# P times V over the 128 keys that straddle the tile edge, with two 64-row corrections in two PSUM banks

## The chip, the cores and the metric

The kernel runs on the 8 cores of one Trainium2 chip. Each core does its own 256 of the 2 x 1024 tokens and exchanges nothing with the others. The time is device microseconds of the slowest core for one launch.

## What is computed

A transformer block with adaptive layer norm, in float32: modulation from `c`, sliding-window attention (window 128, 32 query heads, 8 key-value heads of 128), and a gated feed-forward part.

```python
mod = (_silu(L0_c) @ L0_wmod).reshape(L0_c.shape[0], 6, 1, -1)
h = _layernorm(x, axis=-1) * (1 + ca) + sa
x = x + ga * _L0_attn_ref(h, L0_attn_wq, L0_attn_wk, L0_attn_wv, L0_attn_wo)
h = _layernorm(x, axis=-1) * (1 + cb) + sb
x = x + gb * _L0_ffn_ref(h, L0_ffn_w12, L0_ffn_b12, L0_ffn_w3, L0_ffn_b3)
...
qg = q.reshape(B, S, N_KV_HEADS, G, HEAD_DIM)
scores = jnp.einsum('bqhgd,bshd->bhgqs', qg, k) * sm_scale
allowed = (j <= i) & (j > i - SLIDING_WINDOW)
attn = jax.nn.softmax(jnp.where(allowed[None, None, None], scores, neg), axis=-1)
out = jnp.einsum('bhgqs,bshd->bqhgd', attn, v).reshape(B, S, N_Q_HEADS * HEAD_DIM)
```

## The kernel before

**Tiles and units.** A core holds three tiles of 128 tokens: tile 0 the 128 tokens before its own, tiles 1 and 2 its own (`TILES`, `TOK`). Attention runs in 16 units (`ORDER`): a unit is one key-value head and one tile t of 128 queries, with the four query heads of that key-value head. A query sees the 128 keys up to itself, so a unit's keys lie in tiles t and t+1. The scores come in four blocks of 32 queries times 4 heads, 160 keys each; `merge` (L861) folds them to 128 columns: column c stands for key c of tile t+1 where the query reaches it, and for key c of tile t elsewhere. The softmax runs on the folded columns.

**Two-part numbers.** Products are float32 in three passes of the form `float32r`: high times high, high times low, low times high (`mm3`, L325 to L327). For each operand ACT casts the high part and DVE subtracts it for the low part: `result_hi`/`result_lo` for the result of P times V, `p_hi`/`p_lo` for P, `split` on both engines for the weights.

**P times V** (`p_times_v`, L394) multiplies all of P with the V rows of tile 1, and the P values under a mask (`mask` on POOL, `pm`) with the difference of V between the other tile and tile 1. Both go to the bank `pAv` with 512 columns (4 heads x 128 queries), six products a unit. The V differences are projected from differences of the tokens (`d32`, `dT`), so `vS` has V of tile 1 and two differences.

**The order.** Each engine has its own queue in program order, written out by hand; semaphores tie them. For unit u PE issues scores (L390), transposes of the normalised P of unit u-1 (L414, bank `pTr`), the projection jobs of `SLOT_JOBS[u]` (`project`: Q, K or V), output projections of `OUTS_OF[u]` (`out_proj`, 12 products of 512 columns), and P times V: up to u = 6 that of unit u-1 at the slot's end, from u = 8 that of unit u-2 behind the scores (`LATE`). A stretch from one unit's scores to the next is called a slot. The next scores wait for the exponentials of this unit (`u_exp`, L657). ACT and DVE go through a slot in a like order: result of P times V, copy of P, one weight split, the first job's copies (`swap` for Q and K: two of 64 partitions), exponentials, further splits, normalisation. After the 16th unit PE does the remaining P times V and projections, the second layer norm's transposes (`second_trans`, L506), the bias by a 2-row product (`up_bias`, L520), and the feed-forward part.

**DMA.** SP loads 46 weight pieces of 512 KB in order into five stages; each load waits for the split of the piece five before. A split writes into a ring of nine places and waits until the piece nine before is used up (`w_free`). ACT issues 16 loads for the late modulation (`load_late`), which DVE multiplies in (`MOD_SLOTS`).

## Time and profile before

| | |
|---|---|
| median of 2 runs | 221.28 us (220.85 to 221.71) |
| the profiled execution | 220.86 us |
| span of core 2 in it (the slowest; all cores: 214.2 to 219.1) | 219.1 us |
| page (core 6): PE busy | 208.2 us, 95% of its 218.1 us |
| page: DVE, ACT, POOL busy | 168.4, 152.0, 83.7 us |
| chain that ended last (page) | PE 88% |
| six products of P times V a unit (core 2, 16 units) | 0.39 to 0.45 us each by their records |

Records of products overlap, as PE is pipelined: what one costs in a row of like ones is the distance from start to start, not its length. An engine's busy share is over the whole span; which wait matters is read from a stretch. In the rows of a timeline a bracket at the end gives the idle time ahead of the instruction and what ended it.

### The profile page before, as it was taken

What the parts mean: (1) busy time and instruction counts of PE and PEld (TensorE: products, weight loads), DVE (VectorE), ACT (ScalarE), POOL (GpSimd) and SP (SyncE); (2) the same over time, 40 slices, a digit from 0 to 9 for tenths busy, and PEclk for the clock granted to TensorE, in tenths of its full rate; (3) what the DMA queues carried; (4) which work ended last, traced back from release to release, by engine and by line L of the source; (5) the groups of instructions that cost most, each with busy time, mean ns of one, the idle gap of its engine ahead of it and who ended that gap; (6) DMA issues with size and microseconds to landing.
All of it is one profiled execution on the core that took longest, in us unless ns stands there. A gap on an engine that the chain in (4) does not pass through costs nothing.

```text
span 218.1 us, 4367 instructions; the slowest of 8 cores (214.2 to 219.1 us)
## 1 busy us (share of the span) xinstructions
PE 208.2 (95%) x1200; PEld 180.5 (83%) x1200; DVE 168.4 (77%) x304; ACT 152.0 (70%) x351; POOL 83.7 (38%) x83
## 2 busy tenths in 40 slices
PE   6989999999799999999969999999999999999993
PEld 3855989979789899898958899999898888777783
DVE  2888978787889687757969788788789886965844
ACT  4767974777997879968498789858576799353210
POOL 4300772255354342515152544535462334521800
PEclk9999889999999999999999999988899999999999
DMA  6899873335383715653674634652478950000002
GB/s 151 277 331 325 283 282 113 99 108 180 98 276 119 252 39 186 206 184 126 159 174 137 191 110 173 210 175 98 134 189 175 231 192 0 0 3 2 0 0 96
DMA packets 11832, 33.17 MB, mean 152 GB/s; under 512 B 1441, under 2 KB 1697, under 8 KB 11810
## 3 DMA queue, kind: packets, MB, share of 16 engines
q1 hardware_dynamic: 8928, 27.53, 41.1%
q10 hardware_dynamic: 2882, 5.38, 8.0%
q8 instruction: 10, 0.16, 0.3%
q14 instruction: 12, 0.10, 0.2%
HBM read 32.38 MB, written 0.52 MB: 151 GB/s over the span
## 4 chain that ended last, share of the span: by engine, by line
PE 88%; ACT 3%; issue 3%; DVE 2%; POOL 2%; ACTq 1%; DVEq 0%; POOLq 0%
PE pP L325 10%; PE pP L327 10%; PE pP L326 10%; PE pY L325 8%; PE pY L326 8%; PE pY L327 8%; PE pS L390 7%; PE pAv L325 4%; PE pAv L327 4%; PE pAv L326 4%; PE pTr L414 3%; PE pP L461 3%; PE pY L461 2%; PE pY L444 1%; ACT pr L657 1%
## 5 line engine op out<-in xcount | busy, mean ns | idle before, releaser
L1153 POOL TENSOR_SCALAR_AFFINE_SELECT pm<-pT 128x512 fp32r<-128x512 f32 x32 | 34.7, 1085 | 70.0 <-ACT pT L649 43.1
L828 DVE TENSOR_TENSOR wr<-stage,wr 128x1024 fp32r<-128x1024 f32 x44 | 55.5, 1263 | 4.3 <-ACT wr L618 4.0
L618 ACT CAST wr<-stage 128x1024 fp32r<-128x1024 f32 x44 | 46.2, 1056 | 0.5 <-DMA stage<-weight_pieces 0.3
L325 PE MATMUL pP<-hT,wr 128*128 128x256 f32 (+1 forms) x120 | 36.1, 301 | 0.4 <-DVE qT L845 0.4
L327 PE MATMUL pP<-hT,wr 128*128 128x256 f32 (+1 forms) x120 | 35.1, 293 | 0.0
L326 PE MATMUL pP<-hT,wr 128*128 128x256 f32 (+1 forms) x120 | 35.1, 292 | 0.0
L325 PE MATMUL pY<-wr,oT 128*128 128x512 f32 x64 | 25.6, 401 | 0.5 <-DVE wr L828 0.5
L326 PE MATMUL pY<-wr,oT 128*128 128x512 f32 x64 | 25.2, 394 | 0.0
L327 PE MATMUL pY<-wr,oT 128*128 128x512 f32 x64 | 25.2, 394 | 0.0
L657 ACT ACTIVATE pr<-pS,mx 128x128 f32<-128x128 f32 x64 | 22.7, 370 | 3.2 <-DVE mx L866 3.0
L1166 POOL TENSOR_TENSOR rB<-rB,tabQ 128x512 f32<-128x512 f32 x16 | 20.7, 1293 | 10.9 <-ACT rB L629 10.6
L325 PEld LDWEIGHTS pP<-hT,wr 128*128 128x128 f32 x120 | 23.4, 195 | 0.6 <-issue 0.6
L326 PEld LDWEIGHTS pP<-hT,wr 128*128 128x128 f32 x120 | 23.4, 195 | 0.0
L327 PEld LDWEIGHTS pP<-hT,wr 128*128 128x128 f32 x120 | 23.3, 194 | 0.0
L390 PE MATMUL pS<-kT,qT 128*128 128x160 f32 x128 | 20.4, 303 | 1.9 <-ACT pr L657 1.9
L390 PEld LDWEIGHTS pS<-kT,qT 128*128 128x128 f32 x128 | 19.0, 191 | 3.8 <-issue 2.9
L628 ACT COPY rB<-pP 64x512 f32<-64x512 f32 (+1 forms) x19 | 10.5, 551 | 12.1 <-PE pP L327 11.9
L1166 POOL TENSOR_TENSOR rB<-rB,tabK 128x384 f32<-128x384 f32 x8 | 9.5, 1188 | 24.3 <-ACT rB L629 24.3
L845 DVE TENSOR_TENSOR qT<-pP,rB 128x512 f32<-128x512 f32 x13 | 9.0, 692 | 9.7 <-POOL rB L1166 9.5
L642 ACT CAST oT<-pAv 128x512 fp32r<-128x512 f32 x16 | 9.4, 586 | 8.5 <-PE pAv L327 8.5
L325 PEld LDWEIGHTS pY<-wr,oT 128*128 128x128 f32 x64 | 12.2, 190 | 2.8 <-issue 0.7
L669 ACT ACTIVATE pr<-pr,rs 128x128 f32<-128x128 f32 x44 | 14.1, 401 | 0.4 <-DVE rs L871 0.3
(214 smaller groups left out, 490.6 us busy)
## 6 DMA issues: line engine op xcount, KB each, us to landing
stage<-weight_pieces SPq DMA_DIRECT2D x44, 512.0 KB, 4.4
mod_late<-wmod_blocks ACTq DMA_DIRECT2D x16, 256.0 KB, 3.0
stage<-weight_pieces SPq DMA_DIRECT2D x4, 256.0 KB, 7.7
mod_first_oT<-wmod_blocks SPq DMA_DIRECT2D x4, 256.0 KB, 7.0
xs<-x_tiles SPq DMA_DIRECT2D x3, 256.0 KB, 3.0
...
```

Source lines behind the costliest of these rows:

```text
L325: nc.tensor.matmul(o, hi_l, hi_r, start=start, stop=False, skip_group_check=True)
L326: nc.tensor.matmul(o, hi_l, lo_r, start=False, stop=False, skip_group_check=True)
L327: return nc.tensor.matmul(o, lo_l, hi_r, start=False, stop=stop, skip_group_check=True)
L390: last = nc.tensor.matmul(pS[:, 256 * w + 32 * w:256 * w + 32 * w + 160], q, kT[:, g, t * P + 32 * w:t * P + 32 * w + 160], start=True, st ...
L461: last = nc.tensor.matmul(bank(h)[:, 0:TOK], stage[:, k // 2, at:at + DH], h32[:, k, :], start=k == 0, stop=k == KT - 1, skip_group_check= ...
L618: nc.scalar.copy(wr[:, n % RING, 0, :], stage[:, n % STAGES, :]).then_inc(w_hi, 1)
L628: nc.scalar.copy(rope_b(r, slice(0, 64))[:, 0:cols], o[64:128, 0:cols])
L657: last = nc.scalar.activation(pr[:, u % 2, i, :], pS[:, 256 * i + P * (i // 2):256 * i + P * (i // 2) + P], ACT.Exp, bias=mx[:, u % 2, i:i ...
L669: last = nc.scalar.activation(pr[:, u % 2, i, :], pr[:, u % 2, i, :], ACT.Copy, scale=rs[:, u % 2, i:i + 1])
L828: nc.vector.tensor_tensor(wr[:, n % RING, 1, :], stage[:, n % STAGES, :], wr[:, n % RING, 0, :], ALU.subtract).then_inc(w_lo, 1)
L1153: last = nc.gpsimd.affine_select(out=pm[:, part], in_=pT[:, part], compare_op=op, fill=0.0, base=0, pattern=[[0, G], [sign, P]], channel_m ...
L1166: nc.gpsimd.tensor_tensor(x, x, rope_table(name, 1), ALU.mult).then_inc(rope_sin, 1)
```

## The change

**The product.** The V rows that all of P is multiplied with are now those of the 128 keys that straddle the edge of the two tiles (keys 64 to 191 of the 256; `BASE_TOKENS`). For queries 0 to 63 of a tile, only the upper 64 of these rows can be wrong, for queries 64 to 127 only the lower 64. So the 128 queries are halved: each half has a bank of 256 columns (4 heads x 64 queries) in `pAT`, which replaces `pAv` and `pTr`, gets three products on all 128 rows and then three on its 64 rows, the two halves alternating (L436 after). The V corrections: tile slot 2 is projected from a token difference as before (now one of 128 columns instead of two), and a new slot 3 is made on ACT and DVE from the two bases (`turn`, `v32`, `crossed_hi`, `crossed_lo`). The mask is four instructions of 256 columns instead of two of 512. The fold takes other columns of the scores, in instructions of the same size.

**The order.** As the second bank of P times V is also that of the transposes, these wait for the whole result of the unit before (`u_olo`). They go behind the slot's first job, P's copies on ACT and DVE behind that job's copies, and `result_lo` ahead of `merge`. P times V is behind the scores of u+2 for all units, the output projection in slot u+3. Behind the last unit the order of five steps changes.

```diff
-EXTRA = {0: ("V", 2, 0), 1: ("K", 4), 3: ("K", 5), 5: ("V", 0, 1), 6: ("V", 1, 1), 7: ("V", 2, 1), 9: ("K", 6), 10: ("K", 7),
+EXTRA = {0: ("V", 2, 0), 1: ("K", 4), 3: ("K", 5), 5: ("V", 1, 1), 6: ("V", 0, 1), 7: ("V", 2, 1), 9: ("K", 6), 10: ("K", 7),
-LATE = 7
+LATE = 1
+BASE_TOKENS = {1: P // 2, 0: P + P // 2}
+CROSSED = {0: 0, 6: 1, 13: 2}
+TRANS_AT = [0, 2, 2, 2, 2, 2, 2, 2, 2, 2, 2, 2, 2, 2, 2, 2]
+MERGE_FIRST = [0, 0, 0, 0, 0, 0, 0, 0, 0, 0, 0, 0, 0, 0, 0, 0]
+P_AT = [0, 1, 1, 1, 1, 1, 1, 1, 1, 1, 1, 1, 1, 1, 1, 1]
-OUTS_OF = [[u - 2] if 2 <= u < LATE else [u - 3] if u > LATE else [] for u in range(UNITS)]
+OUTS_OF = [[u - 3] if u > 2 else [] for u in range(UNITS)]
...
+        pAT = ctx.enter_context(nc.psum_tensor("pAT", [P, 1024], F32))
+        pAv, pTr = pAT[:, 0:512], pAT[:, 512:1024]
...
 def p_times_v(u):
-                mm3(pAv[:], vS[:, 0, 1, cols], vS[:, 1, 1, cols], flat(pT[:, 0]), flat(pT[:, 1]), True, False)
+                banks = [pAv[:, 0:2 * P], pTr[:, 0:2 * P]]
+                base, low, high = (1, 3, 2) if t == 0 else (0, 2, 3)
+                for b, o in enumerate(banks):
+                    mm3(o, vS[:, 0, base, cols], vS[:, 1, base, cols], halves_of(pT[:, 0])[:, b], halves_of(pT[:, 1])[:, b], True, False)
                 pe.wait_ge(u_mask, u + 1)
-                mm3(pAv[:], vS[:, 0, 2 * t, cols], vS[:, 1, 2 * t, cols], flat(pm[:, 0]), flat(pm[:, 1]), False, True
-                    ).then_inc(u_av, 1)
+                pe.wait_ge(v_cross_done, part + 1)
+                for i, j in ((0, 0), (0, 1), (1, 0)):
+                    for b, tile, rows in ((0, high, slice(64, P)), (1, low, slice(0, 64))):
+                        last = nc.tensor.matmul(banks[b], vS[rows, i, tile, cols], flat(pm[rows, b, j]), start=False, stop=i == 1,
+                                                skip_group_check=True)
+                last.then_inc(u_av, 1)
 def trans(u):
                 if u:
                     pe.wait_ge(u_plo, u)
+                    pe.wait_ge(u_olo, u)
...
             p_times_v(14)
+            out_proj(13)
             trans(15)
-            out_proj(13)
+            out_proj(14)
             p_times_v(15)
-            out_proj(14)
             second_trans(0)
-            out_proj(15)
             up_bias(0, 0)
             up_bias(0, 1)
+            out_proj(15)
...
 ACT, value_hi:
+                if t == 1:
+                    nc.scalar.activation(v32[:, 0:width], bank(JOB[name])[:, 0:width], ACT.Copy, scale=turn[:, 0:1]).then_inc(v_turned, 1)
+            def crossed_hi(part):
+                nc.scalar.copy(vS[:, 0, 3, first:first + width], v32[:, 0:width]).then_inc(v_cross_hi, 1)
 ACT, slot:
-                if u >= 1:
-                    p_hi(u - 1)
                 split(SPLITS[u][0])
                 if jobs:
                     take(jobs.pop(0))
-                if u not in (LATE, UNITS - 1):
+                if u and P_AT[u] == 1:
+                    p_hi(u - 1)
+                if u != UNITS - 1:
                     exps(u)
...
 DVE, value_lo and d_sub_block:
+                if t == 0:
+                    nc.vector.scalar_tensor_tensor(out=v32[:, 0:width], in0=bank(JOB[name])[:, 0:width], scalar=turn[:, 1:2],
+                                                   in1=v32[:, 0:width], op0=ALU.mult, op1=ALU.add).then_inc(v_crossed, 1)
+            def crossed_lo(part):
+                nc.vector.tensor_tensor(vS[:, 1, 3, at], v32[:, 0:width], vS[:, 0, 3, at], ALU.subtract).then_inc(v_cross_done, 1)
+                nc.vector.tensor_tensor(d32[:, k, 0:64], x[:, 5], x[:, 3], ALU.subtract).then_inc(d_sub, 1)
+                nc.vector.tensor_tensor(d32[:, k, 64:P], x[:, 0], x[:, 2], ALU.subtract).then_inc(d_sub, 1)
...
 POOL, mask:
+                    for b, (sign, op) in enumerate(((1, ALU.is_gt), (-1, ALU.is_ge))):
+                        last = nc.gpsimd.affine_select(out=pm[:, b, part], in_=pT[:, part, :, 64 * b:64 * b + 64], compare_op=op, fill=0.0,
+                                                       base=-64 * (1 - b), pattern=[[0, G], [-sign, 64]], channel_multiplier=sign)
```

**PE's queue in slot 2.** Rows of the program with what each waits for; `pS<-kT,qT` are scores, `pP<-hT,wr` a Q job, `pTr<-ident,pr` or `pAT<-ident,pr` transposes, `pY<-wr,oT` an output projection, `pT,vS` and `pm,vS` P times V. Before:

```order
L390 MATMUL pS<-kT,qT 128x160 [waits rope_done,u_exp]
L390 MATMUL pS<-kT,qT 128x160 x3
L414 MATMUL pTr<-ident,pr 128x4x32 [waits u_norm,u_plo]
L414 MATMUL pTr<-ident,pr 128x4x32 x3
L325 MATMUL pP<-hT,wr 128x256 [waits rope_done,w_lo]
...
L325 MATMUL pY<-wr,oT 128x512 [waits u_olo,w_lo,rope_done]
...
L325 MATMUL pAv<-pT,vS 128x512 [waits u_phi,u_plo,v_done,u_olo]
...
L325 MATMUL pAv<-pm,vS 128x512 [waits u_mask]
...
L390 MATMUL pS<-kT,qT 128x160 [waits rope_done,u_exp]
```

And of the change:

```order
L414 MATMUL pS<-kT,qT 128x160 [waits rope_done,u_exp]
L414 MATMUL pS<-kT,qT 128x160 x3
L341 MATMUL pAT<-pT,vS 128x256 [waits u_phi,u_plo,v_done]
...
L436 MATMUL pAT<-pm,vS 128x256 [waits u_mask,v_cross_done]
...
L341 MATMUL pP<-hT,wr 128x256 [waits rope_done,w_lo]
...
L447 MATMUL pAT<-ident,pr 128x4x32 [waits u_norm,u_plo,u_olo]
L447 MATMUL pAT<-ident,pr 128x4x32 x3
L414 MATMUL pS<-kT,qT 128x160 [waits rope_done,u_exp]
```

The projection and the P times V that ended the slot are gone from it; behind the transposes come the scores of unit 3.

**PE's queue behind the scores of unit 15.** The first `pT,vS` row is unit 13, the second unit 14. Before:

```order
L390 MATMUL pS<-kT,qT 128x160 x3
L325 MATMUL pAv<-pT,vS 128x512 [waits u_phi,u_plo,v_done,u_olo]
...
L325 MATMUL pAv<-pm,vS 128x512 [waits u_mask]
...
L414 MATMUL pTr<-ident,pr 128x4x32 [waits u_norm,u_plo]
L414 MATMUL pTr<-ident,pr 128x4x32 x3
L325 MATMUL pY<-wr,oT 128x512 [waits u_olo,w_lo]
...
L325 MATMUL pAv<-pT,vS 128x512 [waits u_phi,u_plo,v_done,u_olo]
```

And of the change:

```order
L414 MATMUL pS<-kT,qT 128x160 x3
L341 MATMUL pAT<-pT,vS 128x256 [waits u_phi,u_plo,v_done,u_olo]
...
L436 MATMUL pAT<-pm,vS 128x256 [waits u_mask,v_cross_done]
...
L341 MATMUL pY<-wr,oT 128x512 [waits u_olo,w_lo]
...
L447 MATMUL pAT<-ident,pr 128x4x32 [waits u_norm,u_plo,u_olo]
L447 MATMUL pAT<-ident,pr 128x4x32 x3
L341 MATMUL pAT<-pT,vS 128x256 [waits u_phi,u_plo,v_done,u_olo]
```

The projection of unit 12 stood between the transposes of unit 14 and its P times V, and now stands ahead of the transposes.

**ACT's queue in slot 15.** `oT<-pAv` is the result of unit 13, `pT<-pTr` the copy of P of unit 14, `pr,sums<-pS` the exponentials of unit 15, `wr<-stage` the weight split. Before:

```order
L642 CAST oT<-pAv 128x512 [waits u_av,u_out]
L649 CAST pT<-pTr 128x512 [waits u_trans,u_av]
L657 ACTIVATE pr,sums<-pS,mx 128x128 [waits u_max,u_trans]
L657 ACTIVATE pr,sums<-pS,mx 128x128 x3
L618 CAST wr<-stage 128x1024 [waits w_loaded3,w_free]
```

And of the change:

```order
L700 CAST oT<-pAT 128x2x4x64 [waits u_av,u_out]
L715 ACTIVATE pr,sums<-pS,mx 128x128 [waits u_max,u_trans]
L715 ACTIVATE pr,sums<-pS,mx 128x128 x3
L664 CAST wr<-stage 128x1024 [waits w_loaded3,w_free]
L707 CAST pT<-pAT 128x512 [waits u_trans,u_av]
```

The copy of P went from ahead of the exponentials and the split to behind both; DVE's queue has the subtraction of P behind that of the split in the same way.

## Rows read from the trace of the kernel before

**Rows 1.** Windows of core 2: stretch, length, busy per engine (instructions), clock, DMA
```profile
45.74:54.01 8.27, 8.13 (x54) 7.66 (x55) 6.74 (x11) 5.93 (x15) 4.46 (x4) 1.00 0.39 133
...
104.92:110.76 5.84, 5.84 (x49) 5.84 (x48) 5.28 (x11) 4.14 (x12) 2.10 (x2) 1.00 0.32 114
...
170.64:178.00 7.36, 6.81 (x39) 5.74 (x40) 7.26 (x10) 5.64 (x14) 4.38 (x4) 1.00 0.86 238
...
192.78:200.94 8.16, 8.16 (x38) 6.24 (x37) 4.87 (x14) 3.71 (x6) 1.78 (x2) 1.00 0.01 3
```

**Rows 2.** Timeline of core 2, PE, slots 5 and 6: start, length, operation
```profile
89.43 0.28 PE L325 MATMUL pP<-wr,dT 128*128 128x256 f32 x1
...
90.87 0.40 PE L325 MATMUL pY<-wr,oT 128*128 128x512 f32 x1
...
93.61 0.39 PE L325 MATMUL pAv<-pT,vS 128*128 128x512 f32 x1
...
94.97 1.25 PE L390 MATMUL pS<-kT,qT 128*128 128x160 f32 x8
96.06 0.60 PE L414 MATMUL pTr<-ident,pr 128*128 128x128 f32 x4
96.42 0.37 PE L325 MATMUL pP<-hT,wr 128*128 128x256 f32 x1
...
99.37 0.28 PE L325 MATMUL pP<-wr,hT 128*128 128x256 f32 x1
```

**Rows 3.** Timeline of core 2 around the 2-row bias products (L520)
```profile
195.76 0.39 PE L327 MATMUL pY<-wr,oT 128*128 128x512 f32 x1
196.08 0.29 PEld L520 LDWEIGHTS pP<-b_two,signs 2*128 2x128 f32 x2 [0.35 <-issue]
...
196.73 0.50 PE L325 MATMUL pP<-wr,h2T 128*128 128x512 f32 x1
...
197.07 0.40 PE L326 MATMUL pP<-wr,h2T 128*128 128x512 f32 x1
```

**Rows 4.** Timeline of core 2, slot 8: ACT, then PE
```profile
117.23 0.58 ACT L628 COPY rB<-pP 64x512 f32<-64x512 f32 x1 [0.71 <-PE pP L327]
...
118.43 0.37 ACT L657 ACTIVATE pr<-pS,mx 128x128 f32<-128x128 f32 x1
...
119.81 1.05 ACT L618 CAST wr<-stage 128x1024 fp32r<-128x1024 f32 x1
...
116.92 0.40 PE L325 MATMUL pY<-wr,oT 128*128 128x512 f32 x1
...
120.08 1.32 PE L390 MATMUL pS<-kT,qT 128*128 128x160 f32 x8 [0.25 <-ACT pr L657]
```

**Rows 5.** Timeline of core 2, PE: ahead of unit 14's scores
```profile
170.64 1.32 PE L390 MATMUL pS<-kT,qT 128*128 128x160 f32 x8 [1.11 <-ACT pr L657]
```

**Rows 6.** Timeline of core 2, DVE, from unit 15's merge on
```profile
179.80 0.42 DVE L861 COPY_PREDICATED pS<-other,pS 128x256 f32<-128x256 uint8 x1
180.33 0.69 DVE L866 TENSOR_REDUCE mx<-pS 128x4 f32<-128x512 f32 x1
...
184.28 1.51 DVE L828 TENSOR_TENSOR wr<-stage,wr 128x1024 fp32r<-128x1024 f32 x1 [0.76 <-ACT wr L618]
...
187.23 1.26 DVE L1125 SCALAR_TENSOR_TENSOR b_two<-b_row,ident,b_hi 2x1024 fp32r<-2x1024 f32 x1
188.49 0.76 DVE L1057 TENSOR_TENSOR x<-pY,grow 128x256 f32<-128x256 f32 x2
...
191.10 0.69 DVE L875 TENSOR_TENSOR oT<-pAv,oT 128x512 fp32r<-128x512 f32 x1
191.98 0.55 DVE L1073 TENSOR_SCALAR xhat<-x,mv 128x512 f32<-128x512 f32 x1 [0.18 <-POOL mv L1213]
```

**Rows 7.** Core 2 by line and form: P's copy, masks (busy, mean ns)
```profile
L649 ACT CAST pT<-pTr 128x512 fp32r<-128x512 f32 x16 | 9.4, 590 | 3.7 <-PE pTr L414 3.6
...
L1153 POOL TENSOR_SCALAR_AFFINE_SELECT pm<-pT 128x512 fp32r<-128x512 f32 x32 | 35.0, 1093 | 71.4 <-ACT pT L649 38.0 <-DVE pT L879 33.3
```

More of the change, by code:

```diff
@@ L335, in bank_free, with project_t @@
                     pe.wait_ge(v_done, VALUE[before] + 1)
+                    if before[1] == 1:
+                        pe.wait_ge(v_turned, before[2] + 1)
+                    elif before[1] == 0:
+                        pe.wait_ge(v_crossed, before[2] + 1)
                 else:
                     pe.wait_ge(rope_done, ROPE[before] + 1)
-            def project_t(name, piece, at):
+            def project_t(name, piece, at, between=None):
                 first = 0 if name[0] == "K" else P
@@ L344, in project_t @@
                 for i, col in enumerate(at):
+                    if i and between is not None:
+                        trans(between)
                     o = bank(j)[:, i * width:(i + 1) * width]
@@ L355, in project @@
                     wait_split(pe, PIECE[piece])
-                    project_t(name, piece, (0, KT * P))
+                    project_t(name, piece, (0, KT * P), between)
                     pe.sem_inc(w_free, 1)
@@ L397, in p_times_v @@
                 pe.wait_ge(u_plo, u + 1)
-                pe.wait_ge(v_done, max(VALUE["V", 1, V_PART[g]], VALUE["V", 2 * t, V_PART[g]]) + 1)
+                part = V_PART[g]
+                pe.wait_ge(v_done, max(VALUE["V", i, part] for i in range(TILES)) + 1)
                 if u:
@@ L427, in out_proj @@
                 for h in range(G):
+                    if h == 2 and between is not None:
+                        trans(between)
                     piece, at = ("wo", g, h // 2), (h % 2) * D
@@ L656, in exps @@
                 for i in range(4):
-                    last = nc.scalar.activation(pr[:, u % 2, i, :], pS[:, 256 * i + P * (i // 2):256 * i + P * (i // 2) + P], ACT.Exp, bias=mx[:, u % 2, i:i + 1],
+                    last = nc.scalar.activation(pr[:, u % 2, i, :], pS[:, 256 * i + 64:256 * i + 192], ACT.Exp, bias=mx[:, u % 2, i:i + 1],
                                                 accum_out=sums[:, u % 2, i:i + 1])
@@ L1005, in _ @@
             for u in range(UNITS):
-                if 3 <= u <= LATE:
+                if u > LATE and not MERGE_FIRST[u]:
                     result_lo(u - 2)
@@ L1019, in _ @@
                 jobs = list(SLOT_JOBS[u])
[L1020 to L1021 removed]
+                if u and P_AT[u] == 0:
+                    p_lo(u - 1)
                 if jobs:
                     take(jobs.pop(0))
[L1024 removed]
+                if u and P_AT[u] == 1:
+                    p_lo(u - 1)
+                if u != UNITS - 1:
                     recip(u)
+                if P_AT[u] == 2:
+                    p_lo(u - 1)
                 while to_add:
@@ L1175, in _ @@
             pool.memset(signs32[:], -1.0).then_inc(b_signs, 1)
+            pool.memset(turn[:], 1.0).then_inc(turns, 1)
+            pool.wait_ge(turns, 1)
+            for i in range(2):
+                nc.gpsimd.affine_select(out=turn[:, i:i + 1], in_=turn[:, i:i + 1], compare_op=ALU.is_ge, fill=-1.0, base=(-64, 63)[i],
+                                        pattern=[[0, 1]], channel_multiplier=1 - 2 * i).then_inc(turns, 1)
             pool.memset(steps[:], 1.0).then_inc(gate_b3, 1)
```

125 lines of the change are left out of this document (74 added, 51 removed).

## Prediction

> **What bounds the kernel now.** I read the windows cut at the starts of the scores first, then the timeline of TensorE (PE), then ScalarE (ACT) and VectorE (DVE) between two scores, then the end. All rows are of core 2, the slowest (219.1 us); its execution took 220.86, so 1.8 us lie around the span, and the median of the runs is 221.28. A slot below is the stretch from one unit's scores to the next.
>
> In the slots PE is nearly always busy. Slots 1 to 7 run from 45.74 to 110.76 (65.0 us), slots 8 to 14 from there to 178.00 (67.2), and from the scores of unit 15 to the second transposes of the second layer norm at 200.94 it is 22.9 [rows 1]. Where nothing waits, start-to-start times give PE's prices [rows 2]: 12 products of 256 columns take 1.44 (0.120 each), 12 of 512 columns (an output projection) 2.74, the six 512-column products of P times V 1.36, scores 1.09 (0.98 where a 512-column product follows), four transposes 0.36, a Q job 2.95. A K job is 12 products of 384 columns, 2.08 by the same rate. What PE gains or loses counts in full; what the other engines lose counts where PE comes to wait.
>
> **P times V itself.** Per unit six products of 512 columns go (1.36). Six of 256 columns come on the full rows, 0.72, and then three pairs of 64-row products of 256 columns. If a pair overlaps fully it costs one product: 0.36. That alone makes 1.08, a saving of 0.28, or 4.5 us over 16 units.
>
> The trace has no 64-row product, but it has a change of the row count: the 2-row products of the bias after 128-row ones. From 195.76 to 197.07 there are four starts, the last full product, two 2-row ones and the first full one after them; they take 1.31 where four 512-column products at 0.228 take 0.91 [rows 2, 3]. So entering and leaving costs 0.40 together: the weights of the first small product, and of the first large one after it, are not loaded ahead. I charge that to each unit: 0.72 + 0.20 + 0.36 + 0.20 = 1.48, 0.12 more than now, **+1.9 us** in 16 units. The Trainium skill (TensorEngine Tiling (Array Packing), Key Properties) says that a change of the tiling mode drains the engine, while another tile of the same mode does not. By that a 64-row product after a 128-row one pays like the 2-row one in the trace; without it the sum would be 1.08 a unit.
>
> Between what bounds? Below: no price for the change of rows, 1.08. Above: pairs that do not overlap, 0.72 + 0.20 + 0.72 + 0.20 = 1.84. In between lie weights loaded one after another: two loads start 0.11 apart even with two rows (0.29 for both, 0.18 for one) [rows 3], so six take 0.66 and the unit about 1.78. I take 1.48, since the two halves use different rows and write different banks. The same skill's TensorE: Matmul & The Clock Gate (Part 3, The mechanism) has weight loads overlap where row groups differ, which would give the same 1.48.
>
> **The order, with P times V held at 1.36.** Three things move: transposes of unit u-1 go behind the slot's first job, ACT's copy of P behind that job's copies and ahead of the exponentials, and P times V and the output projection keep a distance of two and three units from the start.
>
> Slots 1 to 7. The next scores wait for the exponentials. Today, in slot 8, a Q job ends at 116.92, ACT copies from 117.23, the exponentials start at 118.43 and give way to a cast at 119.81, and the scores start at 120.08: 3.16 after the job [rows 4]. The copy of P (about 0.5 of 0.59, as neighbours overlap) now lies in between: 3.65 [rows 4, 7]. PE has for that time: slot 1 transposes and a K job (2.44), slot 2 only the transposes (0.36), slot 4 transposes and a projection (3.1), slots 3 and 5 to 7 more than 4.5. So slot 2 has a gap of 3.3, slot 1 of 1.2, slot 4 of 0.5. The slots: 0.98 + 2.95 + 3.65 = 7.6; with P times V 8.95; 10.5; 8.95; three of 9.85. Sum 65.5 against 65.0: **+0.5**. The same work is done by the end of slot 7 in both.
>
> Slots 8 to 14. By the same prices: 8.95, 10.5, 10.5, 11.3, 8.3, 6.9 and 7.1 (here the transposes wait for DVE's half of the unit before, as both now use one bank). Sum 63.5 against 67.2: the present waits of the transposes for their normalised rows vanish, as a job now lies ahead. I leave in the wait of 1.11 ahead of the scores of unit 14 [rows 5], where DVE is late, and which the change does not touch: **-2.6**.
>
> The end. From the scores of unit 15 (time 0) PE does P times V of 13 (to 2.34), the projection of 12 (5.1), transposes of 14 (5.45), and next in its queue stands P times V of 14, which needs P of 14. Today a projection lies between these two. ACT and DVE: result of 13 to 3.95 (0.31 until ACT starts, 0.59, 0.69), merge and maximum 1.2 more (5.15), exponentials 1.4 (6.55), the weight cast 1.0 (7.55), only then P's copy (8.1); DVE must subtract the weights first (1.2 to 1.5 from 7.6) and then P (0.69): 9.5 at the earliest [rows 4, 6, 7]. PE waits 4.0. Second wait: P times V of 15 is now followed at once by the transposes of the second layer norm, without a projection between. After the projection of 13, DVE still has P of 15 (0.36 + 0.31 + 0.5 + 0.69, to 1.9), the bias row (1.26), the norm's first part (2.6), the result of 15 (0.69) and the scaling (0.55): 6.9 [rows 6]. PE arrives after 0.36 + 2.75 + 1.36 = 4.45: a wait of 2.5. Piece by piece: 0.98 + 1.36 + 2.75 + 0.36 + 4.0 + 1.36 + 2.8 + 6.9 + 0.36 + 0.66 (bias) + 2.8 (projection of 15) + 4.5 = 28.8 against 22.9. The last piece is today 4.95, from the end of that projection to 200.94 with the bias between [rows 1, 3]; its 18 products alone are 4.1, and I take 4.5. So **+6.0**. The first of these waits cannot be under 1.5 (P's copy and subtraction behind the transposes). It may reach 4.8 if the four masks of 256 columns cost as the two of 512 do (1.09 mean [rows 7]) and the lower half is late.
>
> The start. The first V part adds two 512-wide ACT copies (0.59) and two DVE operations (0.69) ahead of or in slot 0, while the differences halve. PE's queue there covers most of it: **+0.3**, between 0 and 2.5. The later parts' extra operations are 256 wide and stand behind the exponentials, where ACT has 1.7 us to spare in a slot (4.14 of 5.84, 5.64 of 7.36 busy [rows 1]): nothing, at most 0.4 each. SP's loads follow the casts and keep their order; ring places freed by projections come a slot later in slots 4 and 6, just ahead of the casts that need them.
>
> **Sum.** 1.9 + 0.5 - 2.6 + 6.0 + 0.3 = +6.1 on 220.86: **227.0 us**.
>
> **Rivals.**
> - The pairs do not overlap, or their weights load in turn: 1.78 to 1.84 a unit, 16 times 0.30 to 0.36 more, 232 to 233. For it: loads 0.11 apart [rows 3]. Against: separate rows and banks.
> - The change of rows is free: the 0.40 of [rows 3] belongs to the bias products (their operand has 2 rows, not 64). Then a unit costs 1.08 and the time is 227.0 - 6.4 = 220.6, not slower. It decides from 1.40 a unit downward: there the sum falls under 225.7, the upper edge of "within 2%" (about what a measurement of this kernel can tell from no change).
> - The waits of the end do not come, because exponentials or casts run earlier than my chain has them: 1.5 instead of 4.0 and about 0.5 instead of 2.5, 222.5. For it: ACT has idle time in [rows 1]'s last slots. Against: the queues' order is fixed.
> - Both of the last two: 216, faster. For it only that nothing excludes either.
>
> **How the numbers follow.** The forecast 0.42 (its own range 224.5 to 229.5); no overlap 0.24; free change of rows 0.15; no waits at the end 0.12; both 0.07. The range reaches from the free change of rows to no overlap, 220 to 233. Within 2% (216.9 to 225.7) hold the third and fourth and 0.05 of the first: 0.32. Faster by over 2%: 0.06. Slower by over 2%: the rest, 0.62.
>
> **What would show it.** On PE's rows of P times V: starts of the full products 0.12 apart; first starts of the 64-row products equal within a pair, and the stretch from the first full product to the next job 1.48 (1.08 or 1.8 for the rivals). A gap of about 3 us ahead of the scores of unit 3. A gap of about 4 us ahead of P times V of 14, released by DVE's subtraction of P, and one of 2.5 ahead of the second layer norm's transposes. Slots 8 to 14 at 64 to 65 us. The forecast is wrong if PE enters the 64-row products without a gap, or if P's copy for unit 14 is done by the time the transposes end plus 1 us.

## The result and the profile after

| | kernel before | changed kernel |
|---|---|---|
| median, us | 221.35 (10 runs) | 241.5 (11 runs) |
| profiled execution, us | 220.86 | 242.74 |
| span of its slowest core, us | 219.1 (core 2) | 240.9 (core 6) |

The ratio of the two is 1.0916, 95% interval 1.0882 to 1.0951: slower by 9%. The forecast was 227.0 with a range of 220 to 233. The direction came, the size was missed by 14.5 us. The ratio leaves out two of the eleven executions (243.24 and 256.01), in which the cores of one die took longer at a lower clock.

From the page of the changed kernel (core 6): its 40 slices, then the shares of the chain that ended last.

```profile
span 240.9 us, 4662 instructions; the slowest of 8 cores (234.5 to 240.9 us)
...
PE   6789999999399999999999999999978939779994
...
PEclk9998889999769889999999999999997986979999
...
PE 66%; ACT 9%; issue 8%; DVE 8%; DMA 4%; POOL 1%; SPq 1%; ACTq 1%; DVEq 0%; POOLq 0%
```

PE is busy throughout but for holes in slices 11, 30, 33 and 35. In or right behind each hole the row of the clock has its low digits: 7 and 6 in 11 and 12, 7 in 31, 8 and 6 in 33 and 34, 7 in 36. The 8 in slices 14 and 15 have no hole by them. The chain is PE's for 66%; 8% are VectorE's and 9% ScalarE's (in the kernel before PE has 88% on core 6 and 59% on core 2, so this share alone says little). The kernel before is cut at 45.74, 110.76, 178.00 and 200.94 [rows 1]. The same four stretches of the changed kernel, then short ones at two holes (columns: stretch, length, busy time and count of PE, PEld, DVE, ACT, POOL, granted clock, DMA share, GB/s):

```profile
47.11:118.58 71.47, 66.85 (x445) 61.68 (x445) 56.38 (x92) 54.58 (x139) 23.75 (x38) 0.91 0.45 151
118.58:187.69 69.11, 66.28 (x442) 59.57 (x441) 55.27 (x93) 52.33 (x129) 23.74 (x39) 0.98 0.47 159
187.69:222.66 34.97, 27.23 (x126) 21.50 (x124) 15.45 (x35) 12.88 (x27) 7.98 (x12) 0.85 0.04 15
222.66:240.90 18.24, 14.93 (x80) 12.18 (x80) 10.40 (x19) 2.94 (x7) 4.40 (x2) 1.00 0.08 30
...
64.70:68.00 3.30, 3.28 (x13) 3.30 (x14) 3.30 (x6) 2.09 (x5) 1.32 (x4) 0.50 0.74 256
...
197.70:199.30 1.60, 1.57 (x8) 1.38 (x8) 0.00 (x0) 0.00 (x0) 1.59 (x3) 0.50 0.00 0
199.30:202.00 2.70, 2.70 (x11) 2.17 (x11) 0.69 (x1) 0.59 (x1) 0.00 (x0) 0.50 0.00 0
```

Against the forecast (its terms, with 0.12 of P times V added for each unit in the stretch):

| stretch | before | forecast | changed |
|---|---|---|---|
| start to the scores of unit 1 | 45.7 | 46.0 | 47.1 |
| slots 1 to 7 | 65.0 | 66.2 | 71.5 |
| slots 8 to 14 | 67.2 | 65.5 | 69.1 |
| scores of 15 to the second transposes of the norm | 22.9 | 29.2 | 35.0 |
| from there to the end | 18.2 | 18.2 | 18.2 |

**P times V of one unit**, timeline of core 6, PE and weight loads (PEld), with the first pairs in narrower windows. It answers to [rows 2, 3].

```profile
119.56 0.39 PE L341 MATMUL pAT<-pT,vS 128*128 128x256 f32 x1
...
120.26 0.28 PE L343 MATMUL pAT<-pT,vS 128*128 128x256 f32 x1
...
120.46 0.18 PEld L436 LDWEIGHTS pAT<-pm,vS 64*128 64x128 f32 x2
...
120.47 0.39 PE L436 MATMUL pAT<-pm,vS 64*128 64x256 f32 x2
...
120.69 0.39 PE L436 MATMUL pAT<-pm,vS 64*128 64x256 f32 x4
...
121.01 0.19 PEld L341 LDWEIGHTS pP<-hT,wr 128*128 128x128 f32 x1
...
121.23 0.28 PE L342 MATMUL pP<-hT,wr 128*128 128x256 f32 x1
```

From the first full product to the sixth it is 0.70, then 0.21 to the first pair, whose two weight loads and two products stand in one row each (they start together), the other two pairs from 120.69, and the next job at 121.01: 1.45, where 1.48 was forecast. The second product of the next job comes 0.22 behind its first, 0.10 more than in a run of equal products.

**Two holes.** Timeline of core 6, PE: slots 2 and 3, then the end. In brackets the idle time ahead and what ended it.

```profile
61.81 0.63 PE L447 MATMUL pAT<-ident,pr 128*128 128x128 f32 x4 [1.38 <-DVE oT L944]
64.72 2.47 PE L414 MATMUL pS<-kT,qT 128*128 128x160 f32 x8 [2.29 <-ACT pr L715]
66.80 0.61 PE L341 MATMUL pAT<-pT,vS 128*128 128x256 f32 x1
67.21 0.41 PE L342 MATMUL pAT<-pT,vS 128*128 128x256 f32 x1
...
68.41 1.01 PE L436 MATMUL pAT<-pm,vS 64*128 64x256 f32 x6
69.34 0.58 PE L341 MATMUL pP<-hT,wr 128*128 128x256 f32 x1
```

```profile
192.98 0.60 PE L447 MATMUL pAT<-ident,pr 128*128 128x128 f32 x4
197.73 0.55 PE L341 MATMUL pAT<-pT,vS 128*128 128x256 f32 x1 [4.15 <-DVE pT L948]
198.07 0.41 PE L342 MATMUL pAT<-pT,vS 128*128 128x256 f32 x1
...
200.80 0.63 PE L342 MATMUL pY<-wr,oT 128*128 128x512 f32 x1
201.23 0.63 PE L343 MATMUL pY<-wr,oT 128*128 128x512 f32 x1
...
212.21 0.63 PE L552 MATMUL pS<-ident,xhat 128*128 128x128 f32 x4 [2.83 <-DVE xhat L1144]
...
214.38 0.63 PE L343 MATMUL pY<-wr,oT 128*128 128x512 f32 x1
214.81 0.63 PE L341 MATMUL pY<-wr,oT 128*128 128x512 f32 x1
```

The two waits of the end are those of the forecast, at the places and with the releasers it named: 4.15 for 4.0, 2.83 for 2.5. In slot 2 it is 2.29 for 3.3 ahead of the scores of unit 3, and 1.38 stand ahead of the transposes, which the forecast did not have there. What stands behind the waits is not in the forecast: 512-column products 0.43 apart instead of 0.23 [rows 2], scores of unit 3 in 2.07 instead of 1.05. A granted clock of 0.50 is the lower level, 1.2 GHz.

### The profile page after: what moved, and what is told of

Same layout as the page of the kernel before. It is cut to its first block, busy times and chain, and to the rows that moved or that the text cites. A ratio compares the mean times of both kernels' runs of the same rounds, so it can differ in the third digit from the quotient of the medians.

```text
span 240.9 us, 4662 instructions; the slowest of 8 cores (234.5 to 240.9 us)
## 1 busy us (share of the span) xinstructions
PE 217.5 (90%) x1296; PEld 188.0 (78%) x1296; DVE 170.8 (71%) x314; ACT 154.4 (64%) x357; POOL 76.8 (32%) x118
## 3 DMA queue, kind: packets, MB, share of 16 engines
q1 hardware_dynamic: 8928, 27.53, 34.7%
## 4 chain that ended last, share of the span: by engine, by line
PE 66%; ACT 9%; issue 8%; DVE 8%; DMA 4%; POOL 1%; SPq 1%; ACTq 1%; DVEq 0%; POOLq 0%
PE pP L341 8%; PE pP L342 7%; PE pP L343 7%; PE pS L414 6%; PE pY L341 6%; PE pY L342 6%; PE pY L343 6%; ACT pr L715 4%; DMA mod_first_oT<-wmod_blocks 4%; PE pAT L436 3%; PE pAT L341 3%; PE pAT L447 3%; PE pAT L343 3%; PE pAT L342 3%; PE pP L496 2%
## 5 line engine op out<-in xcount | busy, mean ns | idle before, releaser
L886 DVE TENSOR_TENSOR wr<-stage,wr 128x1024 fp32r<-128x1024 f32 x44 | 56.3, 1279 | 6.8 <-ACT wr L664 6.5
L1224 POOL TENSOR_SCALAR_AFFINE_SELECT pm<-pT 128x256 fp32r<-128x256 f32 x64 | 27.6, 465 | 32.7 <-ACT pT L707 30.8
L341 PE MATMUL pP<-hT,wr 128*128 128x256 f32 (+1 forms) x120 | 37.0, 308 | 0.0
L342 PE MATMUL pP<-hT,wr 128*128 128x256 f32 (+1 forms) x120 | 35.2, 293 | 0.0
L343 PE MATMUL pP<-hT,wr 128*128 128x256 f32 (+1 forms) x120 | 35.2, 293 | 0.0
L341 PE MATMUL pY<-wr,oT 128*128 128x512 f32 x64 | 27.9, 436 | 0.0
L342 PE MATMUL pY<-wr,oT 128*128 128x512 f32 x64 | 26.9, 420 | 0.0
L343 PE MATMUL pY<-wr,oT 128*128 128x512 f32 x64 | 26.5, 415 | 0.0
L414 PE MATMUL pS<-kT,qT 128*128 128x160 f32 x128 | 22.0, 318 | 3.8 <-ACT pr L715 3.8
L414 PEld LDWEIGHTS pS<-kT,qT 128*128 128x128 f32 x128 | 19.9, 201 | 6.3 <-issue 5.6
L700 ACT CAST oT<-pAT 128x512 fp32r<-128x512 f32 x16 | 9.4, 587 | 16.5 <-PE pAT L436 16.5
L944 DVE TENSOR_TENSOR oT<-pAT,oT 128x512 fp32r<-128x512 f32 x16 | 11.0, 688 | 8.7 <-ACT oT L700 8.7
L1237 POOL TENSOR_TENSOR rB<-rB,tabK 128x384 f32<-128x384 f32 x8 | 8.4, 1056 | 26.5 <-ACT rB L675 26.5
L341 PEld LDWEIGHTS pY<-wr,oT 128*128 128x128 f32 x64 | 13.3, 208 | 3.2 <-issue 0.6
L343 PEld LDWEIGHTS pY<-wr,oT 128*128 128x128 f32 x64 | 13.1, 205 | 3.1
```

What stands on the lines that cost most here:

```text
L341: nc.tensor.matmul(o, hi_l, hi_r, start=start, stop=False, skip_group_check=True)
L342: nc.tensor.matmul(o, hi_l, lo_r, start=False, stop=False, skip_group_check=True)
L343: return nc.tensor.matmul(o, lo_l, hi_r, start=False, stop=stop, skip_group_check=True)
L414: last = nc.tensor.matmul(pS[:, 256 * w + 32 * w:256 * w + 32 * w + 160], q, kT[:, g, t * P + 32 * w:t * P + 32 * w + 160], start=True, st ...
L700: nc.scalar.copy(halves_of(oT[:, u % 2, 0]), av_halves).then_inc(u_ohi, 1)
L886: nc.vector.tensor_tensor(wr[:, n % RING, 1, :], stage[:, n % STAGES, :], wr[:, n % RING, 0, :], ALU.subtract).then_inc(w_lo, 1)
```

## The experiments

The chips of the experiments granted 0.81 in the full slots to every kernel on most cores, so the kernel before takes 233 us there. Each ratio is to the kernel before on the same chip, with its 95% interval behind it; a point is a hundredth of this ratio, 2.33 us. The Trainium skill (TensorE: Matmul & The Clock Gate, Part 1, Seeing it yourself) names a level of 13/16 for a whole die under dense products. The traces agree with the level, but not with the whole die: in the run on one row group (below), cores 0 and 1 have 0.81 from 75 to 180 us, and cores 2 and 3 of the same die 1.00.

**The changed kernel again.**

> The changed kernel itself once more, beside the others of this call and the kernel before on one chip, since the chip of the first four runs granted less clock in the full slots to every kernel (kernel before 232.9 there). Both theories: a ratio of 1.088 to 1.095 to the kernel before.

1.0913 (1.0890 to 1.0936), 254.85 against 233.34: the ratio of the first chip holds, and this is the mark for all that follows.

**Work in the waits.**

```diff
@@ PE, slot 2, behind trans(1)
+                if u == 2:
+                    fill(22, pAv[:, 0:P])      # fill: n transposes of ident
@@ PE, the end
+            fill(44, pAv[:, 0:P])
             p_times_v(14)
...
             p_times_v(15)
+            pe.wait_ge(u_exp, UNITS)
+            fill(28, pS[:, 0:P])
             second_trans(0)
```

> The changed kernel with identity transposes put on TensorE in three of its waits: 22 behind the transposes in slot 2, 44 ahead of P times V of unit 14, 28 ahead of the second layer norm's transposes. Nothing else moves, the output is the same. Theory A (the granted clock falls in these waits and the products behind them run at the lower level): the waits stay as long, but scores and P times V of unit 3 and its Q job come back to 1.05, 1.5 and 2.95 (slot 3 at 10.6 to 10.8 instead of 12.3 to 14.0), the projection of 13 from 4.06 to 4.28 to about 2.85, the one of 15 from 4.30 to 4.44 to about 2.85; in all 4.5 to 6 us: 235.5 to 237. Rival B (those products are slow since they share PSUM or the buses with the work that ended the wait): the lengths stay, 241 to 242.

1.0695 (1.0650 to 1.0741): 2.2 points, 5.1 us less. Windows of the changed kernel on such a chip (core 1, whose span is 251.2), from the transposes of 14 on: the wait, then P times V of 14 and the projection of 13, then the projection of 15.

```profile
203.65:208.51 4.86, 0.60 (x6) 0.39 (x4) 2.08 (x4) 3.85 (x11) 1.61 (x3) 0.81 0.00 0
208.51:215.00 6.49, 6.49 (x25) 5.23 (x26) 0.69 (x1) 0.59 (x1) 1.47 (x3) 0.62 0.00 0
224.01:228.31 4.30, 4.30 (x13) 3.42 (x13) 1.21 (x4) 2.52 (x4) 0.00 (x0) 0.63 0.02 4
```

The same with the waits filled (core 2):

```profile
201.46:206.61 5.15, 5.15 (x49) 5.15 (x48) 2.08 (x4) 3.85 (x11) 1.92 (x4) 1.00 0.00 0
206.61:210.91 4.30, 4.30 (x28) 3.48 (x27) 0.69 (x1) 0.59 (x1) 1.16 (x2) 1.00 0.02 4
220.03:222.87 2.84, 2.84 (x14) 2.36 (x14) 1.30 (x4) 2.62 (x4) 0.00 (x0) 1.00 0.00 0
```

VectorE and ScalarE do the same in the wait, P comes as late as before, but 6.49 became 4.30 and 4.30 became 2.84 at a clock of 1.00. The transposes ran on a little beyond the wait (5.15 for 4.86 here, slot 2 at 10.45 for 10.03). Slot 3 is at 12.30 on every core, where the changed kernel has 13.6 to 15.0 on these chips. Theory A holds: idle time of TensorE costs a second time, in the products behind it. The Trainium skill (TensorE: Matmul & The Clock Gate, Part 1, HAM oscillation) describes this for waits on transfers, where the work after each wait starts at the lower clock; here it is waits on other engines.

**The old products in the new order.**

```diff
-                for b, o in enumerate(banks):
-                    mm3(o, vS[:, 0, base, cols], ...halves_of(pT[:, 0])[:, b], halves_of(pT[:, 1])[:, b], True, False)
+                last = mm3(pAv[:, :], vS[:, 0, base, cols], vS[:, 1, base, cols], flat(pT[:, 0]), flat(pT[:, 1]), True, False)
...
+                last = mm3(pAv[:, :], vS[:, 0, high, cols], vS[:, 1, high, cols], pm[:, :, 0], pm[:, :, 1], False, True)
```

> P times V as six products of 512 columns on 128 rows in one bank, as before, in the changed kernel's order and with its masks (the second three use the crossed V on all rows, so the output is not the reference's). Theory A (the new arithmetic is worth about +0.1 to 0.2 a unit, the order the rest): P times V takes 1.36, and the time is 1.6 to 2.9 lower, 238.5 to 240; all three long waits and the fall of the clock behind them stay. Rival B (changing the row count is what costs, in P times V and in what follows): 228 or less, slots 8 to 14 at 64 and the end at 30 or less.

1.0915 (1.0841 to 1.0990). No gain can be told from this interval. Rival B falls: with the old products the loss is whole. In its trace slots 6 and 7 take 11.37 against 11.44, 0.07 a unit, and the scores of unit 3 still come behind a hole (slot 3 at 13.3 to 14.5).

**Both halves on one row group.**

```diff
-                    for b, tile, rows in ((0, high, slice(64, P)), (1, low, slice(0, 64))):
+                    for b, tile, rows in ((0, high, slice(0, 64)), (1, low, slice(0, 64))):
```

> Both halves of the correction use rows 0 to 63, so that no two of the six 64-row products can run together (the output is not the reference's). Theory A (the two row groups run at the same time): the six products come apart, first starts 0.11 to 0.12 from one another instead of equal in pairs, P times V 0.36 longer a unit (1.84), 3 to 5.8 us more in all as some of it falls into waits: 244.5 to 247. Rival B (they did not really run together): unchanged within 1 us.

1.1259 (1.1212 to 1.1307): 3.5 points, 8 us more, above the 3 to 5.8 expected. Its PE rows on core 2, which had the full clock, in two views (the narrower one first in the fence):

```profile
87.29 0.38 PE L436 MATMUL pAT<-pm,vS 64*128 64x256 f32 x1
...
87.29 0.97 PE L436 MATMUL pAT<-pm,vS 64*128 64x256 f32 x6
88.19 0.38 PE L341 MATMUL pP<-hT,wr 128*128 128x256 f32 x1
```

Now one product starts at 87.29 where there were two, and the stretch to the next job is 0.90 instead of 0.55: 0.35 a unit, the 0.36 of the forecast. At a clock of 0.81 slots 6 and 7 are 0.40 longer, 6.4 us over 16 units. Most of the other 1.7 is in the end: from the scores of 15 to the second transposes core 0 takes 37.0 at a mean clock of 0.82, where it took 34.7 at 0.85, and three units explain 1.1 of these 2.3. The two row groups do run together.

**No change of the row count.**

```diff
-                    for b, tile, rows in ((0, high, slice(64, P)), (1, low, slice(0, 64))):
+                    for b, tile, rows in ((j, (high, low)[j], slice(0, P)),):
```

> The correction as three products of 256 columns on all 128 rows instead of three pairs on 64: same number of columns in a row if a pair runs together, no change of the row count (the output is not the reference's). Theory A (the change of rows costs about 0.4 a unit): from the first full product to the next job 1.08 instead of 1.48 to 1.56, in the slots where TensorE is the bound (4 to 11) 0.40 to 0.48 less each; 4 to 6 us less, a ratio of 1.064 to 1.074. Rival B (the change of rows is free or hidden): within 1.5 us of the changed kernel.

1.0734 (1.0717 to 1.0751): 1.8 points, 4.2 us less. PE at the full clock (core 0): last full product, three corrections, next job.

```profile
194.81 0.28 PE L343 MATMUL pAT<-pT,vS 128*128 128x256 f32 x1
194.93 0.52 PE L436 MATMUL pAT<-pm,vS 128*128 128x256 f32 x3
195.29 0.40 PE L341 MATMUL pY<-wr,oT 128*128 128x512 f32 x1
195.52 0.40 PE L342 MATMUL pY<-wr,oT 128*128 128x512 f32 x1
```

From the last full product to the next job 0.48 instead of 0.75 (120.26 to 121.01), and the next job's second product follows after 0.23 without a delay. Slots 4 to 11 are 0.44 shorter each. The change of rows is what eats the saving, as forecast.

**The K job in slot 2.**

```diff
-EXTRA = {..., 3: ("K", 5), ...}
+EXTRA = {..., 2: ("K", 5), ...}
```

> The K job of slot 3 is moved into slot 2, behind the transposes, where TensorE now waits 2.3 us for the exponentials. Theory A (slot 2's wait and the lower clock in slot 3 are one loss, and work in the wait takes it away): slot 2 stays near 10 us or grows by at most 0.7, slot 3 falls from 12.3 to 14.0 to 8.5 to 9.5; 3 to 4.5 us less: 237 to 238.5. Rival B (ScalarE is the bound in slots 2 and 3, 9.4 of 9.9 us busy, and the job's copies only lengthen its queue): slot 2 grows by 1 or more, slot 3 at 11 or more, 240 to 242.

1.0818 (1.0769 to 1.0866): about 2.2 us less, under the 3 to 4.5 expected. Slot 2 stayed at 10.0, slot 3 fell to 11.37 from 13.6 to 15.0, and its spread over the cores went. The lower clock is gone; on core 1 PE still waits 0.7 in slot 2 and 1.0 in slot 3. The slot 3 of both theories was put for the full clock; at 0.81, theory A's 8.5 to 9.5 would be 10.5 to 11.7 (an estimate, divided by 0.81), so its slot 3 came, but not its whole gain.

**The copy of P behind the exponentials.**

```diff
-P_AT = [0, 1, 1, 1, 1, 1, 1, 1, 1, 1, 1, 1, 1, 1, 1, 1]
+P_AT = [0, 2, 2, 2, 2, 2, 2, 2, 2, 2, 2, 2, 2, 2, 2, 1]
```

> In slots 1 to 14 ScalarE copies P behind the exponentials instead of ahead of them, and VectorE subtracts it behind the reciprocal. Theory A (the copy that lies ahead of the exponentials is what the scores wait for in slots 1 and 2): slot 1 0.4 to 0.5 shorter, slot 2 0.8 to 0.9 shorter (10.0 to 9.2), slot 3 no longer than now; 1.3 to 3 us less, a ratio of 1.078 to 1.086 against 1.091 for the changed kernel. Rival B (P times V of unit 1 then waits for its own P in slot 3, so that the wait only moves): slots 2 and 3 together as long as now (23.6 to 25), a ratio of 1.088 to 1.095.

1.0921 (1.0874 to 1.0967): no gain. Slot 1 is 0.49 shorter, the copy's price, and slot 2 0.26 longer (10.29); slot 3 stays at 13.4 to 15.0. Rival B's total came, though not by its wait: the scores of 3 still come 2.06 late. ScalarE now idles ahead of the exponentials (core 0):

```profile
63.95 0.37 ACT L715 ACTIVATE pr<-pS,mx 128x128 f32<-128x128 f32 x1 [0.84 <-DVE mx L935]
```

It waits for the maximum of VectorE, which from 60.85 on has the weights, the result of unit 0 and the merge ahead of it without a gap. In the changed kernel (core 6) this maximum is done at 62.79 and the exponentials start at 63.07, so the copy hid only 0.28. In slot 2 VectorE's queue is late, not this copy.

**The crossed V of part 2 a slot earlier.**

```diff
-CROSSED = {0: 0, 6: 1, 13: 2}
+CROSSED = {0: 0, 6: 1, 12: 2}
```

> The hi and lo parts of the crossed V of part 2 are made at the end of slot 12 instead of slot 13. Theory A (TensorE's 1.3 us ahead of the 64-row products in slot 14 are a wait for them): this wait goes, slot 14 falls from 8.95 to about 7.5, from 10.3 on the cores with a low clock behind it; 1.3 to 2.8 us less, a ratio of 1.079 to 1.086. Rival B (ScalarE and VectorE are held up in slot 12 and 13 by it, or the masks come next): slots 12 to 14 together at least as long, 26.3.

1.0871 (1.0833 to 1.0908), which overlaps the mark and is short of the 1.079 to 1.086 expected. In the trace of core 0 slot 14 went from 8.96 to 7.76 and slot 13 from 7.45 to 8.07. The wait was real, 1.3 us that the changed kernel's waits put down to VectorE's crossed V; about half of it is won (slots 12 to 14 take 25.6 for 26.3).

**The order of the end.**

```diff
@@ ACT and DVE, slot 15
+                    p_hi(u - 1)        # ahead of exps(15); p_lo(14) ahead of recip(15)
@@ DVE, behind the slots
-            result_lo(14); p_lo(15); [b_two]; second_norm(0); second_stats(0); result_lo(15); second_apply(0)
+            [b_two]; result_lo(14); second_norm(0); second_stats(0); p_lo(15); second_apply(0); result_lo(15)
@@ POOL
-            mask(15); second_rstd(0)
+            second_rstd(0); mask(15)
```

> Order of the end only: in slot 15 ScalarE copies P of 14 ahead of the exponentials of 15 and VectorE subtracts it ahead of the weights; behind the slots VectorE makes the bias row first, then the norm's first part, then P of 15, the scaling and the result of 15, and GpSimd the norm's root ahead of the masks of 15. Theory A (the end is lost to two chains of ScalarE and VectorE and to the clock behind them): the wait ahead of P times V of 14 falls from 4.4 to about 1.7, the one ahead of the second layer norm's transposes from 2.9 to under 0.5, the projections of 13 and 15 to about 2.85; from the scores of 15 to the second of these transposes 25.5 to 26.5 instead of 33.9 to 35.0; 7.5 to 9 us less, a ratio of 1.050 to 1.060. Rival B (a new wait takes their place: exponentials of 15 are late for the transposes of 15, the result of 15 for its projection): 29 or more there, a ratio of 1.07 or more.

1.0743 (1.0715 to 1.0771): 4.0 us less, half of what was expected, and both signs of rival B (29 or more, 1.07 or more). From the scores of 15 to the second transposes it is 30.8 to 31.0 on seven cores (34.6 before it on core 1). The wait for P of 14 is 1.88 and the clock still falls behind it; a new wait of 0.93 comes ahead of P times V of 15 and one of 0.64 ahead of the projection of 15, and that projection takes 4.42 at a clock of 0.61. The waits did shorten; the clock did not come back with them.

**With the K job as well.**

```diff
 the order of the end as above, and
-EXTRA = {..., 3: ("K", 5), ...}
+EXTRA = {..., 2: ("K", 5), ...}
```

> The order of the end as in the run above, and besides the K job of slot 3 moved into slot 2, where TensorE waits 2.3 us behind the transposes. Theory A (both losses are waits with a low clock behind them, and independent): slot 2 at 10 to 10.3, slot 3 at 8.6 to 9.6 instead of 12.3 to 14.0, the rest as in the run above; 2.5 to 4.5 us less than it, a ratio of 1.030 to 1.045. Rival B (the loss moves into slots 4 and 5): within 1 us of the run above.

1.0619 (1.0575 to 1.0662): 2.9 us under the run before, where the K job alone won about 2.2. The two gains add up, as far as these intervals tell. The ratio is above 1.030 to 1.045, since the first term was.

**All together.** The order of the end, the K job in slot 2, the crossed V in slot 12, and transposes in two waits. Of the edit only these last are shown.

```diff
+            fill(18, pAv[:, 0:P])
             p_times_v(14)
...
             out_proj(14)
+            fill(9, pAv[:, 0:P])
             p_times_v(15)
```

> Together: the order of the end, the K job in slot 2, the crossed V of part 2 in slot 12, and identity transposes in two waits that are left (18 ahead of P times V of unit 14, 9 ahead of that of 15). Theory A (waits and the clock behind them are the loss, and each goes by itself): a ratio of 1.035 to 1.050; slot 3 and the products of the end at full rate, from the scores of 15 to the second transposes of the second norm 27 to 28. Rival B (the loss comes back elsewhere): 1.055 or more.

1.0408 (1.0380 to 1.0436): 11.8 us of the 21.3 are gone. With the old products:

> The run above with P times V as six products of 512 columns on 128 rows in one bank (the output is not the reference's). Theory A (the new products cost 0.07 to 0.12 a unit more than the old, and nothing hides it once the waits are gone): 1.0 to 2.0 us less than the run above. Rival B (the new products are cheaper in a full slot, or the change of rows costs more than its 0.4 around it): the same or slower, or 4 us less.

1.0367 (1.0346 to 1.0387): 0.9 us less, 0.06 a unit, just under the expected 1.0. At the full clock the two traces differ by 0.12 from the scores of unit 15 to the transposes of 14 (5.30 and 5.18). The whole end is 0.4 longer with the old products (28.07 and 27.68), so the 0.06 is a mean over unlike stretches.

**The kernel before on such a chip.**

> The kernel before once more, for its trace on a chip like that of the experiments, so that its stages stand beside theirs at the same granted clock. Theory A (with the waits gone the changed kernel's slots are as long as the old ones, and what is left is the longer end): its slots 1 to 14 take as long as in the run of all four corrections (146.8) within 2 us, its end from the scores of 15 to the second transposes of the second norm 22.9 instead of 27.7. Rival B (the slots themselves are longer with the new order): slots 1 to 14 take 143 or less.

1.0009 (0.9969 to 1.0049). Windows of core 4: slots 1 to 7, 8 to 14, the end. First the kernel before:

```profile
47.75:118.44 70.69, 70.63 (x410) 65.81 (x410) 53.22 (x88) 52.91 (x134) 25.64 (x23) 0.81 0.50 146
118.44:189.68 71.24, 71.24 (x401) 65.05 (x400) 55.60 (x92) 51.02 (x126) 26.57 (x25) 0.84 0.61 161
189.68:212.62 22.94, 22.86 (x107) 17.95 (x106) 16.32 (x36) 13.91 (x30) 7.32 (x9) 1.00 0.05 18
```

Then the changed kernel with all corrections:

```profile
47.90:121.82 73.92, 71.75 (x445) 66.04 (x445) 57.78 (x92) 55.40 (x141) 24.46 (x38) 0.81 0.52 151
121.82:195.51 73.69, 71.63 (x441) 65.46 (x440) 56.26 (x92) 50.67 (x124) 23.40 (x37) 0.85 0.45 139
195.51:223.19 27.68, 26.18 (x152) 21.26 (x151) 16.07 (x35) 13.84 (x30) 7.39 (x14) 1.00 0.07 25
```

Rival B came: 141.9 against 147.6 in the slots, beside 4.7 in the end. The kernel before leaves PE idle for 0.06 us in 141.9, the corrected one for 4.2 (lengths less busy time). So most of the rest is waits too, short ones: 2.2 in slots 1 to 7, 2.1 in slots 8 to 14, and in the end 1.5, beside 2.4 of transposes that only fill (27 of 0.09). The waits of PE in the corrected kernel's slots (us in total, times, longest):

```profile
PE pAT L447 <- DVE oT L951: 3.4, 4, 1.1
```

These 3.4 of the 4.2 are transposes that wait for VectorE's half of the result of the unit before, in the bank that they now share with it; the kernel before has no such wait there.

**One late operand in the kernel before.**

```diff
-                if u >= 1:
+                if 1 <= u < UNITS - 1:
                     p_hi(u - 1)
...
                 split(SPLITS[u][0])
+                if u == UNITS - 1:
+                    p_hi(u - 1)        # p_lo on DVE alike
```

> One step of the change alone, in the kernel before: in slot 15 ScalarE copies P of 14 behind the exponentials and the weights, and VectorE subtracts it behind the weights. The products, banks and TensorE's order are those of before. Theory A (a late operand costs its wait and then the lower clock): a wait of 3.3 to 4.2 us ahead of P times V of 14, and the products behind it longer by 1.5 to 2.5; 4.5 to 6 us more, a ratio of 1.020 to 1.027. Rival B (only the wait counts, or a part of it is made up later): at most 4 us, 1.017 or less.

1.0179 (1.0089 to 1.0269), 3.8 us more: between the two theories, with an interval that holds both, so the trace has to tell. The wait was 2.2, not 3.3 to 4.2. Windows of core 1, the wait and the products from P times V of 14 to the end of the projection of 13:

```profile
195.50:198.00 2.50, 0.35 (x2) 0.02 (x1) 1.90 (x3) 1.60 (x3) 1.37 (x2) 1.00 0.00 0
198.01:204.26 6.25, 6.25 (x22) 5.06 (x23) 2.56 (x3) 2.66 (x4) 3.46 (x4) 0.73 0.00 0
```

Core 2 of the same execution:

```profile
197.24:202.13 4.89, 4.85 (x22) 3.78 (x23) 2.43 (x3) 2.66 (x4) 2.98 (x4) 1.00 0.00 0
```

On four of the eight cores the clock fell behind the wait, which cost 1.36 us more (6.25 less 4.89), and on four it did not. The end takes 27.0 on the former and 25.6 on the latter, against 22.9 without the edit. So the lower clock needs none of the new products, banks or TensorE orders: one late operand can bring it.

**The same with work in the wait.**

```diff
+            pe.wait_ge(u_olo, UNITS - 2)
+            for _ in range(36):
+                nc.tensor.transpose(pAv[:, 0:P], ident[:], ident[:])
             p_times_v(14)
             trans(15)
```

> The same, with 36 identity transposes on TensorE in that wait. Theory A: the wait is as long, the products behind it at full rate again; 1.5 to 2.5 us less than the run above, a ratio of 1.012 to 1.019. Rival B: as the run above within 0.5 us.

236.89 against 237.05, the same, as rival B had it: the transposes filled 3.85 us between the projection ahead and P times V of 14, where that gap is 2.35 without them, so they delayed it by 1.5. Behind them the clock was 1.00 on core 2, and the same products took 4.66. The end is 26.9 on all eight cores: as long as on the cores that lost the clock without the transposes. Filling longer than the wait gives back what it saves.

## Why the prediction was wrong

**What held.** P times V: the forecast had 1.48 with both row changes, 1.45 was measured, and its price over the old products, 0.12 at the full clock and 0.06 at 0.81, is the +1.9 or less. That 1.45 comes so near is in part luck: 0.10 of it is a late second product at its start (119.56 to 119.78; the old products, put behind the scores, have the same), which the sum lacked, and 0.10 of the price of the row change falls behind it, on the next job. The rival of pairs that do not overlap fell with the run on one row group, the free change of rows with the three full products. The rival without waits at the end fell by the 4.15 and 2.83, which stand where the chain of ScalarE and VectorE had them. With the rule of the Trainium skill (TensorEngine Tiling (Array Packing), Key Properties) that a mode change drains the engine the trace agrees: 0.21 in and 0.20 out, where equal products start 0.12 apart.

**The step that failed** is "what PE gains or loses counts in full", with the waits priced by their length. Every product behind a wait was taken at the rate of [rows 2], where the clock is 1.00. That holds in the kernel before, where the longest wait of PE for another engine from 45.74 to 200.94 is 1.2 us on core 2, which has the clock at 1.00. The change makes waits of 2.3 to 4.2, and in slot 14 two of 1.3 and 0.8, and behind them the clock was at its lower level. On core 6 that cost: in slot 3, against the lengths at the full clock, scores 1.02, P times V 1.09 and Q 0.36; in slot 14 1.6; at the end P times V of 14 1.03, the projections of 13 and 15 1.43 and 1.59. Together 8.1 of the 15.7 us by which this core's span is above the forecast one (240.9 against 219.1 + 6.1). Filling three of these waits, behind which 6.5 of the 8.1 lie, won 5.1 us, which shows the mechanism; the sum over the rows is worked out, not tried.

Another 1.4 of the 15.7 are slots 4 and 5, about 0.7 longer each than on the cores at the full clock. There the clock was at 0.81, not at the lower level, and PE never idle. The kernel before had such a stretch on core 6 too. First the changed kernel, then the kernel before:

```profile
78.20:93.40 15.20, 15.20 (x100) 13.94 (x99) 11.31 (x20) 11.05 (x25) 3.78 (x6) 0.81 0.35 108
143.70:158.80 15.10, 15.10 (x94) 14.09 (x94) 12.50 (x24) 10.13 (x21) 6.13 (x7) 0.81 0.42 143
```

So no run shows this part to come from the change: core 2, on which the forecast was built, had no such stretch in the slots.

**Terms that were mis-sized.** Slots 1 to 7 (+0.5): slot 2 took 9.93, where 9.07 follows from the forecast. It took "3.65 after the job" from slot 8, where ScalarE waits for the job [rows 4], and left VectorE out. In slot 2 it is 4.4: the transposes wait 1.38 for VectorE's half of the result, ScalarE idles 0.48 for them ahead of P's copy, and VectorE's maximum is done only 0.28 ahead of the exponentials. Slots 8 to 14 (-2.6): the crossed V of part 2 was charged with "at most 0.4", its wait was 1.3; and the gain stood against slots 12 to 14 of the core that was slowest before (24.96 there, 22.2 to 22.9 on the others). The end (+6.0): the piece of 6.9 from the projection of 13 to the second norm's transposes took 7.72. P of 15, the bias row and the norm came in a row on VectorE as forecast; what the sum lacked are mostly hand-overs, as 0.18 from GpSimd's root to the scaling and 0.25 from the scaling to the transposes. The start (+0.3): 47.1 where 46.0 was forecast, within its stated 0 to 2.5.

**What stays open.** Whether the waits that are left in slots 2, 3, 13 and 14 come from the shared bank alone: they are the transposes' waits for the result of the unit before, but no run gives them a bank of their own. What brings the 0.81 in slots 4 and 5 of some cores. And what makes a wait lower the clock on one core and not on another.
